# Chains by query tile in two attention layers, and one product for the transposed input behind a scan

**Trace summary.** How to read it: one execution, slowest core, us unless ns; L and a number is a source line. 1 busy time by engine, 2 the same in 40 slices (tenths; PEclk the granted TensorE clock), 3 DMA queues, 4 the chain that set the end, 5 groups by cost and what they waited for, 6 DMA issues and landing times.

```text
span 625.2 us, 10254 instructions
## 1 busy us (share of the span) xinstructions
PE 531.3 (85%) x3840; PEld 278.2 (44%) x3856; DVE 307.8 (49%) x810; ACT 266.2 (43%) x578; POOL 123.9 (20%) x123
## 2 busy tenths in 40 slices
PE   4899888999898777999999999759878899499884
PEld 3565543346355333555555556425424334144332
DVE  4746489966376522000000001736567894587772
ACT  1246546564634362333333331335605557046553
POOL 9314501011110108800000000125721001010000
PEclk9999999999968798999999997769969999679997
DMA  5711310000220200000000000320141010200000
GB/s 139 305 49 41 80 53 25 2 3 2 77 51 8 69 2 1 1 1 0 1 2 0 1 1 3 95 59 3 18 84 21 17 19 2 42 2 22 6 10 10
DMA packets 41482, 20.77 MB, mean 33 GB/s; under 512 B 19464, under 2 KB 40521, under 8 KB 41290
## 3 DMA queue, kind: packets, MB, share of 16 engines
q1 hardware_dynamic: 38560, 15.43, 10.2%
q10 hardware_dynamic: 2872, 4.68, 2.1%
HBM read 6.54 MB, written 0.79 MB: 12 GB/s over the span
## 4 chain that ended last, share of the span: by engine, by line
PE 53%; DVE 22%; issue 7%; DMA 7%; ACT 5%; SPq 4%; POOL 1%; DVEq 0%; ACTq 0%; POOLq 0%
PE st_ps L917 13%; DVE rowmax L1259 13%; PE st_ps L929 9%; PE st_ps L872 7%; PE ring L836 5%; PE o_ps L909 5%; SPq L732 3%; DMA q_pack<-qp 2%; PE ring L813 2%; ACT probs_e L1092 2%; PE ring L988 2%; DMA q_pack<-shift_t 2%; PE ring L999 1%; PE ring L819 1%; DMA z_scratch<-attn 1%
## 5 line engine op out<-in xcount | busy, mean ns | idle before, releaser
L1259 DVE TENSOR_REDUCE rowmax<-ring 128x1 f32<-128x512 f32 (+1 forms) x288 | 183.5, 684 | 39.5 <-PE ring L836 29.6
L1092 ACT ACTIVATE probs_e<-st_ps 128x1024 f32<-128x1024 f32 x144 | 144.8, 1024 | 96.2 <-PE st_ps L872 80.2
L917 PE MATMUL st_ps<-dist_sb,idb_sb 128*128 128x512 bf16 x252 | 97.7, 394 | 0.1
L836 PE MATMUL ring<-k_odd,q_pack 96*128 96x256 bf16 (+1 forms) x224 | 67.2, 360 | 23.4 <-DMA q_pack<-qp 6.5
L1205 ACT ACTIVATE w_sb<-st_ps 64x2 f32<-64x2 f32 x255 | 42.2, 165 | 92.1 <-PE st_ps L929 92.1
L929 PEld LDWEIGHTS st_ps<-w_sb 64*64 64x64 f32 x508 | 47.7, 131 | 59.2 <-ACT w_sb L1205 59.2
L929 PE MATMUL st_ps<-w_sb 64*64 64x2 f32 x508 | 69.4, 204 | 4.2 <-ACT w_sb L1205 4.2
L1439 DVE TENSOR_TENSOR w_sb<-w_sb 64x512 f32<-64x512 f32 x1 | 0.7, 684 | 135.4 <-ACT w_sb L1205 135.4
L1478 POOL TENSOR_TENSOR rs<-ve,half 128x2 f32<-128x2 f32 x20 | 14.1, 706 | 261.8 <-DVE ve L1330 196.9
L872 PE MATMUL st_ps<-q_pack,k_odd 128*128 128x256 bf16 x320 | 56.9, 294 | 7.7 <-DMA q_pack<-shift_t 5.4
L836 PE MATMUL ring<-k_even,q_pack 96*128 96x512 bf16 x128 | 48.3, 407 | 6.8 <-DMA q_pack<-qp 3.7
(11 more groups left out here) (186 smaller groups left out, 636.1 us busy)
## 6 DMA issues: line engine op xcount, KB each, us to landing
q_pack<-qp SPq DMA_DIRECT2D x72, 64.0 KB, 2.0
k_even<-kp SPq DMA_DIRECT2D x24, 128.0 KB
k_odd<-kp SPq DMA_DIRECT2D x24, 128.0 KB, 2.4
w_sb<-in_w ACTq DMA_DIRECT2D x1, 2048.0 KB
k_odd<-kp SPq DMA_DIRECT2D x18, 64.0 KB
tok_sb<-in_toks ACTq DMA_DIRECT2D x1, 832.0 KB, 7.7
q_pack<-shift_t SPq DMA_DIRECT2D x36, 4.0 KB
ctxT_sb<-in_ctx_t SPq DMA_DIRECT2D x1, 512.0 KB, 5.8
```

Of the source, the lines that this page charges most:

```text
L836: last = nc.tensor.matmul(to, q_rows(u, 0, rows_n)[:, h * T + qt * 128:h * T + (qt + 1) * 128], k_rows(u, 0, rows_n)[:, h * n_keys:(h + 1) ...
L917: nc.tensor.matmul(st_ps[1][:, 0:512], idb_sb[:, :], dist_sb[:, :, :].rearrange("p t k -> p (t k)"), start=True, stop=True)
L1092: nc.scalar.activation(probs_e[n % 3][:, :], st_ps[n % 2][:, :], ACT.Exp, scale=exp_scale(STEPS[n][0])).then_inc(exp_done, 1)
L1259: nc.vector.tensor_reduce(rowmax[gi % 2][:, qt, j0:j0 + n], src[:, :].rearrange("p (h k) -> p h k", h=n), AX_X, ALU.max)\
```

**Timings so far.**

| what | value |
|---|---|
| median of 3 runs | 632.18 us (630.32 to 713.67) |
| the profiled execution's own time | 627.04 us |
| its span | 625.2 us |
| PE busy | 531.3 us (85%) |
| DVE busy | 307.8 us (49%) |
| ACT busy | 266.2 us (43%) |
| chain that ended last | PE 53%, DVE 22%, issue 7%, DMA 7%, ACT 5%, SPq 4% |

**Task.**

```python
# layer 1, its end
def step(s, u_t):
    s = jax.nn.silu(s @ A.T) + u_t
    return (s, s)
_, states = jax.lax.scan(step, zeros, U.transpose(1, 0, 2))
x = residual + jnp.einsum('tbs,sh->bth', states, Cmat)
x = x + mod[:, None, :]

# layer 2: _attn is used twice (SA2 on itself, CA2 on the context)
def _merge_buggy(z):                    # no transpose of heads and tokens
    b, h, s, dh = z.shape
    return z.reshape(b, s, h * dh)
def _attn(q_in, kv_in, resid, ...):
    ...                                 # 16 heads of width 8, softmax; SA2: a * triu
    z = _merge_buggy(jnp.einsum('bhqk,bhkd->bhqd', a, v))
    return _ln(resid + z, g, be)
x = _attn(decoded, decoded, decoded, ...)
x = _attn(x, encoded, x, ...)
y = jax.nn.relu(x @ ffn_w1 + ffn_b1) @ ffn_w2 + ffn_b2
x = _ln(y + x, ffn_g, ffn_b)
# layer 3: CA3, rmsnorm of x, attention on the context, rmsnorm(x + out)
```

**Modification.** The chains of SA2 and CA2 are doubled, one for each query tile of 128 rows: the chain of tile t waits for group 2t + 1 alone, and its items work on half of the columns. Behind the scan, the transposed input of a batch is one product of the states, added on DVE to a part (`preT`) that was formed from the inputs `UT`; for batch 0 that part is formed before the scan. The token form (`ssm`), the second batch's part and its query, key and value projections wait for SA2.0's second step. SA2's key loads use buffers of their own, the one of batch 0 on ACT's DMA queue; loads of CA3's keys wait for SA2's zload. Silu and Exp are called once on a spare column at `warm` 0 and after the scan; there are 14 dummy products instead of 8 at `warm` 0 and 10 more at the scan's start.

```diff
-WARM_UP = (8, 3, 2, 1)
+WARM_UP = (14, 3, 2, 1)
+FIRST_BURST = 10
...
-def chain(u):
+WHOLE = {"stats": 3, "pow": 3, "norm": 3, "nT": 3, "tok": 3, "tokd": 3, "zstore": 2, "zload": 2, "zadd": 2, "relu": 2, "ffout": 2, "qproj": 2, "qsplit": 2,
+         "attnT": 2, "oproj": 2, "outmul": 2}
...
+def halved(item):
+
+    return len(item) > WHOLE[item[0]]
...
+def columns(item):
+
+    return slice(item[-1] * 128, (item[-1] + 1) * 128) if halved(item) else slice(0, T)
...
+def chain(u, t=None):
...
     if layer == SA2:
-        return [("zstore", u), ("zload", u), ("zadd", u)] + norm("a") + [("nT", u, "a"), ("tok", u, "a")] + query
+        return [("zstore", u, t), ("zload", u, t), ("zadd", u, t)] + norm("a") + [("nT", u, "a", t), ("tok", u, "a", t)] + query
     if layer == CA2:
-        return ([("zstore", u), ("zload", u), ("zadd", u)] + norm("a") + [("nT", u, "a"), ("tok", u, "a"), ("relu", u), ("ffout", u)]
-                + norm("b") + [("tokd", u, "b")] + norm("c") + [("nT", u, "c")] + query)
+        return ([("zstore", u, t), ("zload", u, t), ("zadd", u, t)] + norm("a") + [("nT", u, "a", t), ("tok", u, "a", t), ("relu", u, t), ("ffout", u, t)]
+                + norm("b") + [("tokd", u, "b", t)] + norm("c") + [("nT", u, "c", t)] + query)
...
+        if layer in (SA2, CA2):
+            for t in range(QT):
+                line([x for x in chain(u, t) if x[0] != "tok"], ("finish", GROUP_AT[(u, 2 * t + 1)]))
...
-    line([("kload", 11)], ("maskprep",), last_values(7))
+    line([("kload", 11)], ("maskprep",), last_values(7), ("zload", 7, 1))
...
+    underway = ("step", STEP_AT[(GROUP_AT[(6, 0)], 1)])
+    line([("cnorm", 10)], underway)
+    line([("kload", 10)], ("zload", 6, 1))
     for b in range(B):
-        line([("ssm", b), ("xT", b), ("qproj", 2 * SA2 + b), ("qsplit", 2 * SA2 + b), ("qload", 2 * SA2 + b)], ("scan",))
-    line([("cnorm", 10)], ("scan",))
+        line([("pre", b), ("preT", b), ("xT", b)], ("uproj", 4 + b), ("mod2",))
+        line([("xT", b), ("qproj", 2 * SA2 + b), ("qsplit", 2 * SA2 + b), ("qload", 2 * SA2 + b)], ("scan",))
+        line([("ssm", b)], ("xT", b), underway)
+        for t in range(QT):
+            line([("zadd", 2 * SA2 + b, t)], ("ssm", b))
+    line([("scan",)], ("preT", 0))
+    line([("pre", 1)], ("scan",), underway)
+    line([("vproj", 6)], ("scores", GROUP_AT[(6, 0)], 3))
+    for kind in ("qproj", "kproj", "vproj"):
+        line([(kind, 7)], underway)
...
+        kp_self = [w_sb[:, at:at + PARTS * T // 2].bitcast(BF16).rearrange("p (n t) -> p n t", n=PARTS) for at in (W_COLS["q1"][0], W_COLS["w3"][0])]
...
                 elif kind == "zstore":
...
                     for qt in range(QT):
-                        sp.dma_start(z_dram[u][:, qt * 128:(qt + 1) * 128, :].rearrange("h s d -> s h d"),
-                                     attn[b][:, qt, :].rearrange("p (h d) -> p h d", d=8)).then_inc(z_stored[u], 16)
+                        sp.dma_start(z_dram[u][8 * t:8 * (t + 1), qt * 128:(qt + 1) * 128, :].rearrange("h s d -> s h d"),
+                                     attn[b][:, qt, t * 64:(t + 1) * 64].rearrange("p (h d) -> p h d", d=8)).then_inc(z_stored[(u, t)], 16)
...
                 nc.tensor.matmul(scan_ps, W("at", S_STATE), UT[:, :, :].rearrange("p t b -> p (t b)"),
                                  start=True, stop=False, skip_group_check=True).then_inc(scan_pre, 1)
+                keep_clock(FIRST_BURST)
...
                 elif kind == "xT":
-                    taken(pe, ("ssm", item[1]))
-                    turn(item, X[item[1]])
+                    b = item[1]
+                    if b == 0:
+                        pe.wait_ge(first_state, 1)
+                        pe.wait_ge(scan_g, T - 1)
+                    dst = claim(pe, item)
+                    nc.tensor.matmul(dst[:, 0:T], W("cmat", S_STATE), G[:, :, b], start=True, stop=True).then_inc(full(item), 1)
...
-                elif kind == "ssm":
+                elif kind == "pre":
                     b = item[1]
-                    pe.wait_ge(states_done, 1)
+                    taken(pe, ("mod2",))
+                    taken(pe, ("uproj", 2 * CA1 + b))
                     dst = claim(pe, item)
                     for qt in range(QT):
                         to = dst[:, qt * 128:(qt + 1) * 128]
                         nc.tensor.matmul(to, ones_row[:, :], modrow[:, b, :], start=True, stop=False)
-                        last = nc.tensor.matmul(to, G[:, qt * 128:(qt + 1) * 128, b], W("cmat", S_STATE), start=False, stop=True)
+                        last = nc.tensor.matmul(to, UT[:, qt * 128:(qt + 1) * 128, b], W("cmat", S_STATE), start=False, stop=True)
+                    last.then_inc(full(item), 1)
+                elif kind == "preT":
+                    taken(pe, ("pre", item[1]))
+                    turn(item, X[item[1]])
+                elif kind == "ssm":
+                    b = item[1]
+                    dst = claim(pe, item)
+                    for qt in range(QT):
+                        last = nc.tensor.matmul(dst[:, qt * 128:(qt + 1) * 128], G[:, qt * 128:(qt + 1) * 128, b], W("cmat", S_STATE), start=True, stop=True)
                     last.then_inc(full(item), 1)
...
+                elif item == ("warm", 0):
+                    nc.scalar.activation(spare[:, :], col_sb[:, 0:1], ACT.Silu)
...
                         nc.scalar.activation(G[:, t, :], scan_ps[:, (t - 1) * B:t * B], ACT.Silu).then_inc(scan_g, 1)
+                    nc.scalar.activation(spare[:, :], col_sb[:, 0:1], ACT.Exp)
...
+                elif kind == "preT":
+                    src = filled(dve, item)
+                    nc.vector.tensor_copy(XT[item[1]][:, :], src[:, 0:T]).then_inc(free(item), 1)
+                elif kind == "xT":
+                    src = filled(dve, item)
+                    taken(dve, ("preT", item[1]))
+                    nc.vector.tensor_tensor(XT[item[1]][:, :], src[:, 0:T], XT[item[1]][:, :], ALU.add).then_inc(free(item), 1)
...
-                    own(nc.vector.memset(G[:, 0, :], 0.0))
-                    after_own()
-                    dve.wait_ge(scan_g, T - 1)
-                    nc.vector.tensor_tensor(G[:, :, :], G[:, :, :], UT[:, :, :], ALU.add).then_inc(states_done, 1)
+                    nc.vector.memset(G[:, 0, :], 0.0).then_inc(first_state, 1)
```

More of the change, by code:

```diff
@@ L146, in tiles, with span, rest @@
     return [(qt, j, n) for qt in range(QT) for j in range(0, 4, n)]
-def chain(u):
+WHOLE = {"stats": 3, "pow": 3, "norm": 3, "nT": 3, "tok": 3, "tokd": 3, "zstore": 2, "zload": 2, "zadd": 2, "relu": 2, "ffout": 2, "qproj": 2, "qsplit": 2,
+         "attnT": 2, "oproj": 2, "outmul": 2}
+def halved(item):
+    return len(item) > WHOLE[item[0]]
+def span(item):
+    return (item[-1],) if halved(item) else tuple(range(QT))
+def columns(item):
+    return slice(item[-1] * 128, (item[-1] + 1) * 128) if halved(item) else slice(0, T)
+def rest(item):
+    return item[WHOLE[item[0]]:]
+def chain(u, t=None):
     layer = UNITS[u][0]
-    norm = lambda tag: [("stats", u, tag), ("pow", u, tag), ("norm", u, tag)]
+    end = () if t is None else (t,)
+    norm = lambda tag: [("stats", u, tag, *end), ("pow", u, tag, *end), ("norm", u, tag, *end)]
     nxt = u + 2
-    query = [("qproj", nxt), ("qsplit", nxt), ("qload", nxt)]
+    query = [("qproj", nxt, *end), ("qsplit", nxt, *end), ("qload", nxt)]
     if layer == SA0:
@@ L191, in parts @@
         return [("PE", 0.73)]
+    if kind in WHOLE and halved(item):
+        return {"stats": [("DVE", 0.6)], "pow": [("POOL", 0.9)], "norm": [("DVE", 0.35)], "nT": [("PE", 0.2), ("ACT", 0.45)], "tok": [("POOL", 0.9)],
+                "tokd": [("DVE", 0.6)], "zstore": [("SP", 1.2), ("DMA", 2.4)], "zload": [("SP", 0.6), ("DMA", 2.0)], "zadd": [("DVE", 0.3)],
+                "relu": [("PE", 0.3), ("ACT", 0.35)], "ffout": [("PE", 0.5), ("DVE", 0.3)], "qproj": [("PE", 0.3), ("DVE", 0.35)],
+                "qsplit": [("DVE", 0.95)]}[kind]
     wide = 2 if len(item) > 1 and kind in ("kproj", "ksplit", "vproj") and KEYS[UNITS[item[1]][0]] == S2 else 1
@@ L265, in needs @@
                 line([x], ("norm", u, "a"))
-                line([("ffout", u)] if layer in (CA0, CA2) else [("zadd" if layer == SA2 else "oproj", u + 2)], x)
+                line([("ffout", u)] if layer == CA0 else [("oproj", u + 2)], x)
     for u in (0, 1):
@@ L431 @@
 CHAIN = {}
-_n = [0] * B
+_n = [[0] * QT for _ in range(B)]
 for _i in SCHED:
     if _i[0] in IN_CHAIN:
-        _b = UNITS[_i[1]][1]
-        _n[_b] += 1
-        CHAIN[_i] = _n[_b]
+        _b, _t = UNITS[_i[1]][1], span(_i)[0]
+        _n[_b][_t] += 1
+        CHAIN[_i] = _n[_b][_t]
 SIDE = {}
@@ L564, in build_program @@
         bank_free = [sem(f"bank_free{k}") for k in range(RING)]
-        chain_s = [sem(f"chain{b}") for b in range(B)]
-        q_parts = [sem(f"q_parts{b}") for b in range(B)]
+        chain_s = [[sem(f"chain{b}_{t}") for t in range(QT)] for b in range(B)]
```

(66 more changed lines are left out.)

162 lines of the change are left out of this document (84 added, 78 removed).

**Estimate beforehand.** It took the path behind the scan to be a serial tail. Terms -9.5 - 4 + 5 - 4 - 6 + 3 = -15.5 us gave about 616 us from 632, range 602 to 629.

**Effect.** New time over old: 1.0113, so slower.

| | before | after |
|---|---|---|
| median of the timed runs | 631.25 us (628.59 to 713.67, 4 runs) | 637.78 us (636.46 to 638.31, 4 runs) |
| ratio, 95% interval | | 1.0113 [1.0079, 1.0148] |
| profiled execution, its span | 627.04 us, 625.2 us | 638.01 us, 636.2 us |

The change makes the kernel 1.1% slower, some 7 us. Of all executions in this case six took over 700 us, four of 31 of the kernel before and two of four of the experiment without the burst; the ratios leave these out, and those over 1.5% above the fastest of their kernel, among them two of four of the experiment with products twice. The profiled execution of before was on the quick side of its median, so the two spans lie 11 us apart.

The account below looks back on a forecast made before the run.

Parts of the forecast that it names:

- Behind the scan: Between the scan and SA2's first scores product: sum, add, transposes and second batch's projections leave; SA2 starts 9.5 us earlier.
- tile chains: Chains by query tile start their first half one or two groups early: minus 4 us before CA2, minus 6 before CA3.
- The shift row's 4.56 us wait: Group after SA2's start: its shift row queues behind other loads; with CA2's and CA3's key loads moved, 4 us gone.
- The second batch's products back inside SA2.0: In SA2.0's steps: the second batch's products come back there, plus 5 us.
- The extra VectorE work: Some 38 more VectorE operations of about 0.2 us, 7.6 us of work, 3 us of it on the path.
- Tables and burst: Preloaded tables and the burst at the scan's start: about cancel.
- The rival named, loads ahead of the shift rows: Three group boundaries: thirteen loads cost 13.7 us, VectorE all 7.6, tile chains win nothing: 644 us; slower had chance 0.07.

**Why the prediction was wrong.**

The kernel was forecast at 616 us and became 1.1% slower: 637.78 us, ratio 1.0113 [1.0079, 1.0148]. The main cause is that the second batch's fp32 products, with the VectorE work behind them, were taken off the stretch behind the scan and put between SA2.0's steps, where TensorE is the path and ran at 1.2 GHz. SA2.0 grew from 25.4 to 37.5 us and gave back more than the 7.2 us gained in front of it. With these products put back behind the first batch's projections, into the wait for the loads, SA2.0 took 25.8 us, the stretch in front of it 6.0 us more, and the kernel 632.65 us, ratio 1.0037 [0.9994, 1.0080]; that settles some two thirds of the loss. The second miss is the tile chains: 7 us were counted on them, and they won nothing.

- **Behind the scan, 9.5 us forecast.** Right in mechanism and nearly in size: from the last Silu to SA2's first exponential it went from 26.8 to 19.6 us, 7.2 us less. The first batch's values, 2.3 us of products, now stand between the first scores and the first step.
- **The shift row's 4.56 us wait, 4 us forecast.** Gone from the chain of waits, as forecast. No time was gained by it: even with the moved products left out the first group took 10.36 us, against 10.42 before, since VectorE's work on the moved items fills the place.
- **The second batch's products back inside SA2.0, priced at 5 us.** This is the step that failed. In the chain of waits they take 10.64 us: a query or key projection 0.85 to 1.15 us, all at half clock (0.50 over 397 to 424 us), one behind the other and with TensorE busy 16.90 of 17.56 us. Computing them twice lengthened SA2.0 by 9.9 us, leaving them out shortened it by 6.3, and moving them in front, with their additions and splits on VectorE (10.48 us of VectorE work in the first group became 5.77), shortened it by 11.7. The prediction gives no working for its 5 us, which is about half of 10.64, and no VectorE term for these items; behind the scan of the kernel before, such products had run at a mean clock of 0.63 with TensorE busy 11.37 of 12 us.
- **The rest of SA2.0, put at nothing.** With the products left out it still took 31.1 us, and the kernel 631.64 us, ratio 1.0054 [1.0018, 1.0090]. Part is the VectorE work of the first group. The other part is the stretch from the third group to SA2.1: 14.3 us, against 9.6 before, in every traced run but the one with the products in front (12.1). CA3's key and value projections, which the change also holds back to SA2.0's second step, now stand there: 1.02 and 1.05 us of products, and on GpSimd two passes of 1.15 us between the triangle masks that the values wait for. This is read from the trace; no run put them back alone.
- **Tile chains, 10 us less 3 forecast.** Wrong in size. With whole chains put back the kernel took 637.25 us, ratio 1.0112 [1.0048, 1.0177]: no difference that the times show. The waits before CA2 and CA3 did shrink by 3.1 and 2.9 us, but SA2.1 and CA2 grew by 2.0 and 2.4. The extra VectorE work was counted as 38 operations and 7.6 us; against whole chains it was 40 and 9.8 us; an addition, for one, took 0.42 us on 256 columns and 0.29 on half of them. In CA2's body VectorE had 47.4 us of work with tile chains and 42.7 with whole ones, beside a TensorE that was busy 52.0 and 50.7 us. That the extra work is what gave back 4.4 of the 6.0 us is argued and not shown: in CA2's body the chain of waits grew more on TensorE (1.9 us) than on VectorE (0.9 us).
- **Tables and burst, forecast to cancel.** The ten dummy products hold the scan's second step by 2.16 us, and the scan grew from 134.1 to 136.2 us. The Silu table load that was saved had stood beside a product of 1.04 us that ends 0.2 us sooner, so it gave next to nothing. The times without the burst could not resolve 2 us.
- **The input part ahead of the scan, put at nothing.** Forming it for the first batch put 1.69 us of products and 0.75 us of VectorE into the chain of waits before the scan.
- **The rival named, loads ahead of the shift rows.** It gave 644 us. The kernel did end slower, but for another reason: no wait for a shift row is left in SA2.0's chain.

A second explanation of ours fell as well: that TensorE's idle wait for the loads lets the clock drop and that this stretches SA2.0. The windows of the changed kernel look like it (0.21 of 8 us busy, clock 0.70, then 0.50). The Trainium skill, page "TensorE: Matmul & The Clock Gate", section "HAM oscillation — how this bites in real kernels", describes just this: a wait for a transfer, after which the next products start at the low clock. The trace agrees on that first fall. But with 34 dummy products in the wait the clock stayed at 1.00 until 403 us and then went to 0.50, behind 4 us in which TensorE was busy 2.37 between short waits for VectorE. It stayed there while TensorE was busy 21.35 of 22 us, and SA2.0's first group took 17.54 us, against 17.56 without them. So filling the wait with dummy products did not pay. What brings the clock down in that stretch stays open: its short waits, or a property of its products.

**What to carry to other kernels.**

Work taken off a serial stretch is free only where its engines wait. Before moving it, find the engine of the receiving stretch in the chain of waits, price each product by its time in the trace at the clock of that stretch, not at the best one, and count the VectorE work that comes with it. Here the wait for loads in front of a loop was a better home for such products than the loop, though even so the kernel was not faster than before. Halving a chain's operations does not halve their time, so count the records and the busy time of the engine that runs them before splitting.

**What the runs showed of the hardware that was not expected.**

TensorE can be busy nearly without a break and be granted 1.2 GHz all the while. In the run with the wait filled, the clock was 1.00 and 0.99 in the two windows to 403 us and 0.50 from 403 to 425, with 4.00 of 4 and 17.35 of 18 us busy. What ran there were fp32 products of 128 and 256 columns among bf16 scores; before the fall TensorE had run dummy bf16 products of 512 columns and then the first scores, with short waits between them (2.37 of 4 us busy). Behind the scan of the kernel before, the fall came at 383 us, behind 2 us of fp32 products without a break; the longest wait since the scan was 0.72 us.

The same scan can run at either level. In the profiled execution without the burst its steps held the low clock from 253 us on, and in the changed kernel the high one; a window of each, in that order:

```profile
300.00:340.00 40.00, 40.00 (x144) 18.50 (x143) 0.00 (x0) 7.76 (x47) 0.00 (x0) 0.50 0.00 0
```

```profile
300.00:376.00 76.00, 76.00 (x433) 40.77 (x432) 0.00 (x0) 23.73 (x144) 0.00 (x0) 1.00 0.00 1
```

Three products a step make 48 steps in 40 us, 0.83 us each, and 144 in 76 us, 0.53 us each. In the execution at the low level the clock fell under 2 us after the scan's first Silu, with no wait of TensorE over 0.26 us since, and the dummy product in every step did not bring it back up.
